# Loading ScalarE's gelu table at the end of an iteration instead of at the next one's first gelu

**Profiler page.** The page is one execution under the profiler, slowest core; times in us unless marked ns, Lnnn a source line. Parts: engine busy times, 40 slices in busy tenths (PEclk is TensorE's granted clock), DMA queues, the critical chain, the costliest instruction groups (busy, mean ns, idle before and its releaser), DMA issues.

```text
span 1742.2 us, 30837 instructions
## 1 busy us (share of the span) xinstructions
PE 1633.6 (94%) x11560; PEld 1214.1 (70%) x11560; DVE 1495.6 (86%) x2288; ACT 1506.5 (86%) x2313; POOL 1270.5 (73%) x711
## 2 busy tenths in 40 slices
PE   6778699999999999999999999999999998999997
PEld 2334467777777777777777777777777776777886
DVE  6999998998989899998989899998989999994321
ACT  5566689999999999999999999999999999986652
POOL 0644688897969789797979889797978979893000
PEclk8989899999999999999999999999999999999999
DMA  4212111121112122121211121121202112110000
GB/s 169 80 55 67 35 52 49 56 68 44 62 44 65 33 62 61 50 67 44 63 37 57 55 62 62 44 62 44 68 31 65 60 50 62 49 50 1 7 1 13
DMA packets 47172, 91.62 MB, mean 53 GB/s; under 512 B 5424, under 2 KB 5424, under 8 KB 46768
## 3 DMA queue, kind: packets, MB, share of 16 engines
q1 hardware_dynamic: 47024, 89.66, 16.3%
HBM read 84.92 MB, written 4.72 MB: 51 GB/s over the span
## 4 chain that ended last, share of the span: by engine, by line
ACT 38%; PE 33%; DVE 17%; issue 9%; POOL 4%; DVEq 0%; ACTq 0%; POOLq 0%
PE y_ps L404 11%; ACT hid L876 7%; ACT decay L867 7%; DVE state L1387 5%; ACT L876 5%; DVE in_ps L1380 5%; ACT L867 4%; PE a_ps L553 3%; PE a_ps L429 3%; DVE du L1437 3%; PE h_ps L392 3%; POOL state L1584 2%; PE h_ps L394 2%; PE h_ps L393 2%; ACT km L905 2%
## 5 line engine op out<-in xcount | busy, mean ns | idle before, releaser
L1584 POOL TENSOR_TENSOR state<-state,c_all 128x1024 f32<-128x1024 f32 x256 | 628.8, 2461 | 231.7 <-DVE state L1387 229.9
L1387 DVE TENSOR_TENSOR_SCAN state<-decay,in_ps 128x1024 f32<-128x1024 f32 x256 | 584.3, 2283 | 26.1 <-ACT decay L867 9.8
L1597 POOL TENSOR_TENSOR ysum<-ysum,state 128x1024 f32<-128x1024 f32 x224 | 538.8, 2405 | 20.8 <-DVE ysum L1406 2.4
L404 PEld LDWEIGHTS y_ps<-w2s,hid 128*128 128x128 f32 x4096 | 492.3, 192 | 57.1 <-issue 35.5
L404 PE MATMUL y_ps<-w2s,hid 128*128 128x128 f32 x4096 | 514.4, 277 | 10.0 <-DVE acc L1371 8.0
L867 ACT ACTIVATE decay<-dt,par 128x504 f32<-128x504 f32 x512 | 336.1, 705 | 13.9 <-DVE state L1387 12.6
L1380 DVE TENSOR_TENSOR in_ps<-b_ps,du 128x1024 f32<-128x1024 f32 x256 | 313.3, 1224 | 28.1 <-PE b_ps L595 25.4
L876 ACT ACTIVATE hid<-h_ps,par 128x512 f32<-128x512 f32 x256 | 177.5, 693 | 77.2 <-PE h_ps L394 75.7
L876 ACT ACTIVATE hid<-f_ps,par 128x512 f32<-128x512 f32 x256 | 177.6, 694 | 5.5 <-PE f_ps L394 4.8
L1371 DVE SCALAR_TENSOR_TENSOR acc<-y_ps,par,acc 128x128 f32<-128x128 f32 x448 | 124.8, 341 | 63.3 <-PE y_ps L404 63.3
L595 PE MATMUL b_ps<-bc,select_r 128*128 128x512 f32 x256 | 141.1, 551 | 24.5 <-DVE in_ps L1380 24.4
(11 more groups left out here) (143 smaller groups left out, 2655.6 us busy)
## 6 DMA issues: line engine op xcount, KB each, us to landing
c_all<-c_rows SPq DMA_DIRECT2D x256, 256.0 KB, 3.2
xt<-x_t SPq DMA_DIRECT2D x16, 256.0 KB, 2.7
ctxs<-ctx_t SPq DMA_DIRECT2D x16, 256.0 KB, 3.9
xtok<-x_tok SPq DMA_DIRECT2D x16, 256.0 KB, 4.3
out<-acc SPq DMA_DIRECT2D x16, 256.0 KB, 3.5
hid<-w SPq DMA_DIRECT2D x1, 2048.0 KB, 9.7
w2s<-w SPq DMA_DIRECT2D x1, 2048.0 KB, 14.1
par<-params SPq DMA_DIRECT2D x1, 1005.5 KB, 4.9
```

The source lines that it names most:

```text
L404: mm = pe.matmul(y_ps[:, t * P:(t + 1) * P], hid[:, u % HID_RING, t * P:(t + 1) * P], w2s[:, u * D:(u + 1) * D], start=j == 0, stop=j == H ...
L1387: dve.tensor_tensor_scan(state_of(S, n).rearrange("p h t -> p (h t)"), decay[:, n % DECAY_RING].rearrange("p h t -> p (h t)"), in_ps[:].re ...
L1584: pool.tensor_tensor(h, h, c_all[:, n % C_RING, :].unsqueeze(1).to_broadcast([P, HALVES, TOK]), ALU.mult).then_inc(prod_done, 1)
L1597: pool.tensor_tensor(ysum[:, q], ysum[:, q], state_of(S, n), ALU.add).then_inc(add_done, 1)
```

**Timings so far.**

| what | before |
|---|---|
| time, median of three | 1744.12 us |
| the profiled execution's own time, and its span | 1743.97 us, 1742.2 us |
| busy: PE / ACT / DVE / POOL | 94% / 86% / 86% / 73% |
| chain that ended last, by engine | ACT 38%, PE 33%, DVE 17%, issue 9%, POOL 4% |
| ACT_TABLE_LOAD of line 876 (gelu) | 102, 1283 ns each, 15.6 us idle before them, 14.1 of it until PE's h_ps |
| the twelve gelu loads behind the scalings of x2 from 294.93 to 1386.78 us | ScalarE idle 0.71 to 0.73 us before each |

**Reference program.**

```python
# x_conv = silu(conv(x)); dt = softplus(...); h = exp(dt*A)*h + dt*B*x_conv; y = (h*C).sum + x_conv*D; y *= silu(z)
x = _layernorm(x + ssm(x))
x = _layernorm(x + cross_attention(x, ctx))      # x2 of the kernel
flat = x.reshape(T, D)
topk_vals, topk_idx = jax.lax.top_k(flat @ router_w.T, 2)
combine = combine.at[rows, topk_idx].add(jax.nn.softmax(topk_vals))
h = jnp.einsum('td,ehd->eth', flat, fc1_w) + fc1_b[:, None, :]
h = jax.nn.gelu(h, approximate=True)
y = jnp.einsum('eth,eoh->eto', h, fc2_w) + fc2_b[:, None, :]
x = _layernorm(x + jnp.einsum('te,eto->to', combine, y))
```

**Modification.** An activation of one column with the function gelu is added to ScalarE's order at the end of each iteration that has an M stage. It reads `ones` and writes `warm`, which nothing else uses in the loop, and waits for no semaphore. As the silus stand ahead of it, the table load that gelu needs comes directly ahead of it. The functions of all other instructions, and all waits, stay.

```diff
+            def load_gelu_table():
+                act.activation(warm[:], ones[:], ACT.Gelu_apprx_tanh)
+
             def load_exp_table():
...
                     if S is not None:
                         z_silu(S, 0)
                         z_silu(S, 1)
                     if X is not None:
                         x_silu(X, 1 - p, 1)
+                    if M is not None:
+                        load_gelu_table()
```

**After the run.** The edit hardly moved the run time (-0.27%).

| what | before | after |
|---|---|---|
| time, median of ten each | 1745.86 us (1743.72 to 1748.36) | 1741.37 us (1739.53 to 1743.06) |
| ratio to before, 95% interval | | 0.9973 (0.9965 to 0.9981) |
| the profiled execution's own time, and its span | 1743.97 us, 1742.2 us | 1743.06 us, 1741.3 us |
| one iteration, gelu of unit 24 to the next one, mean of eleven | 99.26 us | 99.00 us |
| the iteration without an X stage behind them | 97.43 us | 98.64 us |

The kernel is 4.5 us faster, 0.27%. The profiled execution of after is the slowest of its ten, so the two spans lie only 0.9 us apart. The iterations of the two traces say more than the spans. The eleven run from 296.22 us to 1388.07 us before, and from 297.96 us to 1386.97 us after.

What follows compares the result with a forecast made beforehand. ScalarE and TensorE were taken to bound the kernel in turn where the change acts. Twelve boundaries of about 0.5 us (6 us) plus 1.2 us in the drain, about 7 us, gave 1737 us, between 1733 and 1742.5.

Steps and rivals of the forecast that it cites:

- the gelu comes earlier: At twelve boundaries, ScalarE's gelu of unit 24 starts about 0.5 us earlier (0.72 less 0.2), 6 us in all.
- the gelu's start moves the rest: After unit 24, the chain of waits goes on through ScalarE, so about 0.5 us is gained at each boundary.
- x2 comes later: Scalings of x2 end 1.5 us later and hold TensorE's transposes some 0.3 us; counted as nothing.
- The mechanism named for a slower kernel: Held transposes delay unit 26 and the scan's broadcast; each boundary loses 0.3 us, 1748 us; chance of slower 0.05.
- The drain: Last iterations: the moved load hides entirely in the scalings' 4.65 us wait for GpSimd, gaining about 1.2 us more.

Runs made afterwards that it cites:

- ScalarE's filler: Changed kernel plus two one-column copies on ScalarE ahead of the gelu of unit 16 in each iteration: 1741.03 us, 98.99 us an iteration.
- VectorE's filler: Changed kernel plus two reductions of 128 x 32 on VectorE between the choice of experts and scan 2: 1742.14 us, 99.14 us an iteration.

**Why the prediction was right in direction and range, and its sum too large.**

The prediction said 1737 us, between 1733 and 1742.5: about 0.5 us at each of twelve boundaries and 1.2 us in the drain, 7 us together. The kernel went from 1745.86 to 1741.37 us, 4.5 us faster (0.9973, 0.9965 to 0.9981). The base of the prediction was the first median, 1744.12 us; that of ten is 1.7 us above it.

**The main cause of the outcome.** Moving the gelu table's load out from behind hidden unit 24 brings ScalarE's gelus forward by 0.59 us, and with that takes two waits of TensorE for them away. What TensorE gained by it set what the kernel gained. From its hidden units through the router, TensorE feeds VectorE's choice of experts, scan 2 and GpSimd's products, and that path sets the iteration. VectorE's wait for the router fell from 2.25 to 1.99 us, and the iteration from 99.26 to 99.00 us, the same 0.26 us. In the changed kernel, 0.15 us more work on this path lengthened the iteration by 0.14 us, and 0.17 us more on ScalarE did not. With the path cut loose from the router (scan 2 moved ahead of the choice of experts) the change was worth 0.02 us an iteration. ScalarE's own gain was needed too: with TensorE's wait for one gelu taken away and no load moved, the iteration fell by 0.08 us only.

**The step that held: the gelu comes earlier.** Forecast were 0.5 us, from 0.72 us of idle time less 0.2 us for the small gelu. The gelu of unit 24 came 0.59 us earlier against the silus. The small gelu reads 0.20 us in the timeline, but the scalings start 0.11 us behind its start, so it costs less than its duration.

**The step that failed: "the gelu's start moves the rest".** The prediction took ScalarE's path as the one that sets the iteration, since the chain of waits runs through it. In fact two paths meet at VectorE's scan of state 13: ScalarE's, and the one from TensorE's router through VectorE and GpSimd. Before the change they were less than 0.1 us apart. ScalarE's got 0.59 us shorter, the other 0.26 us, and the longer of them counts. Three runs show it. With the gelu of unit 27 put earlier and no load moved, the second path got 0.24 us shorter, the first not at all, and the iteration fell by 0.08 us, to 99.17. In the changed kernel, which takes 99.00 us, 0.17 us more work on ScalarE left it at 98.99 us, whereas 0.15 us more on VectorE ahead of scan 2 made it 99.14 us. So eleven boundaries gave 2.8 us in place of 5.5. The direction is in part luck: no step of the forecast said that TensorE's way to the router would get shorter, and without that the earlier gelu was worth 0.02 us.

**The step that was counted as nothing: x2 comes later.** The prediction saw the late scalings hold TensorE's transposes and expected 0.3 us, hidden behind ScalarE's next gelus. The hold was 0.13 us (0.73 us for the four transposes in place of 0.60), and it isn't hidden, because TensorE and not ScalarE is on the path there. With the load behind the scalings, where x2 is not late, an iteration took 98.91 us, 0.09 us less than with the change. The mechanism named for a slower kernel was therefore real, but smaller than the waits removed.

**The drain.** Forecast were 1.2 us where the scalings wait 4.65 us for GpSimd. That iteration fell from 92.42 to 91.32 us, by 1.1 us; with the load behind the scalings it took 92.58 us. This term held.

**The sum from the traces.** Eleven iterations give 2.8 us. The first one with a gelu of unit 24 gives 0.6 (from the scalings of x2 to that gelu one iteration later, 103.06 us before and 102.44 after). The drain gives 1.1. Together 4.5 us, the measured difference of the medians. The spans of the two profiled executions, 0.9 us apart, differ from this by two things that none of these terms explains: the one of after was 2.4 us behind at the scalings of the first x2 (195.52 us against 193.16), before the first added instruction runs, and it lost 1.2 us in the iteration without an X stage, where TensorE's granted clock fell (to 0.68 in one stretch of 4 us). How often either stands in the other executions, which have no trace, is not known. So the sum fits the medians if these two are rare or alike in both kernels, which is not shown.

**What to carry to other kernels.**

A wait taken off one engine is worth what the slowest path around the loop gets of it, not what the engine gets. Look for who next waits for that engine, and compare there how much earlier the other arrivals come; here it was 0.26 of 0.59 us. Where the chain of waits has a piece of "issue" (0.52 us here) beside a VectorE instruction longer than its like, look whether GpSimd was at work, since that path doesn't show as a wait. And look in the kernel whether an instruction really reads what the chain names as its releaser: here the chain gave a step to ScalarE that was not ScalarE's. A filler on each engine in turn, measured in the trace, tells in two runs which of them sets a loop's pace.

**What the runs showed of the hardware that was not expected.**

GpSimd held VectorE through no semaphore. A tensor_tensor of 128 x 32 took 2.23 us while GpSimd's product of 2.37 us ran, and 0.19 us elsewhere; the reduction of the same size right before it took 0.19 us.

In the iteration without an X stage TensorE's clock fell in some executions. The windows view of after, around its wait for the attention output; the columns are the window, its length, busy time of each engine, the granted clock, DMA share and GB/s:

```profile
1465.00:1469.00 4.00, 2.22 (x9) 1.06 (x7) 4.00 (x3) 3.56 (x6) 3.82 (x2) 1.00 0.05 15
1469.00:1473.00 4.00, 2.96 (x10) 2.51 (x11) 3.97 (x8) 0.86 (x2) 2.25 (x2) 0.68 0.15 52
```

The granted clock of 0.68 is a mean of stretches at 2.4 and at 1.2 GHz. TensorE had stood idle for 2.20 us just before, and the iteration took 98.64 us. With ScalarE's filler the idle time was 2.00 us, the clock 0.65, the iteration 98.48 us. But after 2.12 us (load behind the scalings) and 2.30 us (VectorE's filler) the granted clock stayed at 1.00 and the iteration took 97.82 and 97.51 us; before the change it stayed at 1.00 after 1.85 us of idle time. So the length of that wait alone doesn't decide it, and whether the change makes the fall more frequent stays open.
